# An earlier inverse of the softmax sums and an earlier spread of the factors in the last head of a cross-attention kernel

## The edit

On VectorE the second plane's low part moves behind the sums' inverse, and the third product's masking (`mixed(2)`) behind two normalisations. On SyncE the spread of the last head but one's factors is issued ahead of the loads of parts 3 and 4 of `wo`, where it was behind them. On ScalarE the third accumulator pair's high part moves ahead of the high part of `wo` 4. The low part of `wo` 4 moves from GpSimd to VectorE.

```diff
@@ SyncE, last block
-                if h == HKV - 1:
-                    spread_factors(HKV * NB - 2)
                 for i in range(2):
                     turn_probs(HKV * (NB - 1) + h, i)
...
-                elif h == 6:
+                if h < HKV - 1:
+                    spread_factors(HKV * (NB - 1) + h)
+                if h == HKV - 2:
                     load_wo(3)
                     load_wo(4)
-                if h < HKV - 2:
-                    spread_factors(HKV * (NB - 1) + h)
@@ ScalarE
                         act_acc_hi(act, 1)
                         act_wo_hi(act, 3)
+                        act_acc_hi(act, 2)
                         act_wo_hi(act, 4)
                     act_pt(act, h, 0)
...
-            act_acc_hi(act, 2)
             act_pt(act, 8 * NB - 1, 1)
@@ GpSimd
-                    for i in (2, 1, 4, 6):
+                    for i in (2, 1, 6):
                         wo_low(i)
@@ VectorE
                     plane_low(b, g, s, 0)
-                    plane_low(b, g, s, 1)
                     keep_sums(h, g, s)
                     dve.wait_ge(sums_kept, 2 * h + 2)
                     step(nc.vector.reciprocal(l_inv[:, :], l_run[:, :]), DVE_LINV)
-                    mixed(2)
+                    plane_low(b, g, s, 1)
                     sums()
                     acc_normalise(0)
                     acc_normalise(1)
+                    mixed(2)
                     acc_low(0)
...
             acc_low(2)
+            wo_low(4)
             wo_low(5)
```

## What the kernel has to compute

```python
q = (query @ wq)   # 32 heads of 128
k = (key @ wk)     # 8 heads of 128, each shared by 4 query heads
v = (value @ wv)
scores = jnp.einsum('bhqd,bhkd->bhqk', q, k) / scale
attn = jax.nn.softmax(scores + m[:, None, :, :], axis=-1)
out = jnp.einsum('bhqk,bhkd->bhqd', attn, v)
return out @ wo    # (32 * 128) x 512
```

## Baseline

| what | before |
|---|---|
| time, median of 3 runs (range) | 981.57 us (981.39 to 983.17) |
| profiled execution: its own time, span | 982.13 us, 980.3 us |
| PE, DVE, ACT, POOL busy in the span | 93%, 75%, 59%, 45% |
| spread of the inverse on PE (L821): idle before it, releaser | 1.97 us, DVE l_inv |
| accumulators' scale by the spread factors (L1408): idle before it, releaser | 1.6 us, DMA fac_all |
| last head's row of factors, issue to landing | 3.8 us |
| last part of `wo` (part 8), issue to landing | 8.0 us |
| first and last product of `project_out`, start | 879.37 us, 899.00 us |

### One profiled run, no edit

How to read it: one execution, slowest core, us unless ns; L and a number is a source line. 1 busy time by engine, 2 the same in 40 slices (tenths; PEclk the granted TensorE clock), 3 DMA queues, 4 the chain that set the end, 5 groups by cost and what they waited for, 6 DMA issues and landing times.

```text
span 980.3 us, 15253 instructions
## 1 busy us (share of the span) xinstructions
PE 908.8 (93%) x5057; PEld 806.3 (82%) x5057; DVE 733.1 (75%) x1368; ACT 579.7 (59%) x963; POOL 444.4 (45%) x375
## 2 busy tenths in 40 slices
PE   6999999999999999999999999999999999999500
PEld 5999999888888889888888888888888888867400
DVE  6576776687796777967788776878779678766777
ACT  2365556666666666756676666766666665674333
POOL 3664661455443455534455444355544357533000
PEclk9999999999999999999999999999999999999655
DMA  9578655664365644655556455476537668692000
GB/s 281 140 140 177 141 77 129 109 112 76 68 160 90 96 85 89 133 105 89 76 117 121 101 83 86 114 116 108 78 66 160 104 127 151 116 246 93 1 0 6
DMA packets 272733, 107.03 MB, mean 109 GB/s; under 512 B 219280, under 2 KB 264080, under 8 KB 272656
## 3 DMA queue, kind: packets, MB, share of 16 engines
q1 hardware_dynamic: 270544, 105.01, 55.1%
q10 hardware_dynamic: 2112, 1.05, 0.4%
HBM read 54.45 MB, written 0.19 MB: 56 GB/s over the span
## 4 chain that ended last, share of the span: by engine, by line
PE 87%; DVE 5%; ACT 3%; issue 2%; POOL 1%; DMA 1%; SPq 0%; DVEq 0%; ACTq 0%; POOLq 0%
PE p_kv L634 18%; PE p_kv L635 18%; PE p_kv L636 18%; PE p_o L636 5%; PE p_o L635 5%; PE p_o L634 5%; PE p_s L636 4%; PE p_s L635 4%; PE p_s L634 4%; DVE sx L1668 2%; PE p_f L706 2%; ACT sq L1182 2%; DMA stage<-in_wk 1%; PE p_kv L881 1%; PE p_kv L882 1%
## 5 line engine op out<-in xcount | busy, mean ns | idle before, releaser
L1228 POOL TENSOR_TENSOR rc<-rc,rs 128x512 f32<-128x512 f32 x112 | 160.5, 1433 | 370.1 <-DVE rs L1355 370.1
L1368 DVE SCALAR_TENSOR_TENSOR planes<-scores,planes 128x896 f16<-128x896 f32 x112 | 134.4, 1200 | 73.0 <-ACT planes L989 72.0
L634 PE MATMUL p_kv<-wv_hi,ct_hi 128*128 128x512 f32 (+1 forms) x448 | 163.4, 365 | 0.8 <-POOL wv_lo L1210 0.8
L635 PE MATMUL p_kv<-wv_lo,ct_hi 128*128 128x512 f32 (+1 forms) x448 | 163.3, 365 | 0.0
L636 PE MATMUL p_kv<-wv_hi,ct_lo 128*128 128x512 f32 (+1 forms) x448 | 162.3, 362 | 0.0
L1384 DVE CUSTOM_DVE_ANT_0 scores<-p_s,mask_sb,n_run 128x896 f32<-128x896 f32 x112 | 128.5, 1147 | 43.0 <-PE p_s L636 41.7
L634 PE MATMUL p_kv<-ct_hi,wk_hi 128*128 128x384 f32 (+1 forms) x440 | 160.4, 365 | 0.0
L636 PE MATMUL p_kv<-ct_hi,wk_lo 128*128 128x384 f32 (+1 forms) x440 | 159.6, 363 | 0.0
L635 PE MATMUL p_kv<-ct_lo,wk_hi 128*128 128x384 f32 (+1 forms) x440 | 159.5, 363 | 0.0
L972 ACT ACTIVATE pt_hi<-turned 128x896 fp32r<-128x896 f16 x112 | 105.9, 945 | 66.5 <-PE p_o L636 46.2
L1233 POOL TENSOR_TENSOR kt_lo<-rc,kt_hi 128x512 fp32r<-128x512 f32 x112 | 133.9, 1196 | 9.0
(11 more groups left out here) (198 smaller groups left out, 1765.2 us busy)
## 6 DMA issues: line engine op xcount, KB each, us to landing
ctx_raw<-in_ctxT SPq DMA_DIRECT2D x42, 256.0 KB, 5.8
stage<-in_wq SPq DMA_DIRECT2D x16, 512.0 KB, 6.7
fac_all<-fac_row SPq DMA_DIRECT2D x55, 128.0 KB, 4.2
turned<-planes SPq DMA_TRANSPOSE x224, 3.0
cos_sb<-in_cosT SPq DMA_DIRECT2D x7, 448.0 KB, 3.8
sin_sb<-in_sinT SPq DMA_DIRECT2D x7, 448.0 KB, 4.3
mask_sb<-in_mask SPq DMA_DIRECT2D x14, 224.0 KB, 3.8
stage<-in_wk SPq DMA_DIRECT2D x4, 512.0 KB, 5.4
```

The costliest lines, as they stand in the source:

```text
L634: nc.tensor.matmul(out, w_hi, x_hi, start=start, stop=False)
L635: nc.tensor.matmul(out, w_hi, x_lo, start=False, stop=False)
L1228: nc.gpsimd.tensor_tensor(rc[:, i // 2, f], rc[:, i // 2, f], rs[:, i // 2, f], ALU.add).then_inc(k_rotated, 1)
L1368: nc.vector.scalar_tensor_tensor(out=planes[:, i, 1, :], in0=scores[:, i, :], scalar=LIFT, in1=planes[:, i, 0, :], op0=ALU.mult, op1=ALU.s ...
```

## Forecast, written ahead of the run

The prediction took the output product's start and end to count: about 1.9 us from the earlier start, mostly eaten by the last part's later landing, leaving about 0.7 us. It forecast 980.9 us, range 979.3 to 982.8 us.

## On the chip

Run time stayed within half a per cent, up by 0.23%.

| what | before | after |
|---|---|---|
| time, median of 20 runs (range) | 981.51 us (980.51 to 983.63) | 983.93 us (982.75 to 986.61) |
| profiled execution: its own time, span | 982.13 us, 980.3 us | 986.61 us, 984.8 us |
| spread of the inverse on PE, start | 872.31 us | 870.99 us |
| first product of `project_out`, start | 879.37 us | 879.21 us |
| last product of `project_out`, start | 899.00 us | 903.56 us |

The ratio of the times is 1.0023, 95% interval 1.0016 to 1.0029: the change makes the kernel about 2.4 us slower.

The account below looks back on a forecast made before the run.

Parts of the forecast that it names:

- The inverse: Before the output product: sums and inverse fit VectorE's 1.10 us gap, so TensorE, idle 1.97 us, starts about 1.9 us earlier.
- The start of the output product: On TensorE after the inverse: the product starts about 1.9 us earlier too, at about 877.4 us.
- The delay of the transfers: SyncE's queue: loads of parts 3 and 4 wait behind the spread for its row, delaying all later transfers about 2 us.
- VectorE has slack there: End of output product: part 7's 3.53 us low part holds VectorE until 895.0 us; about 0.7 of 1.9 us gain remains.
- The strongest way to the other side: Loads lose the full 3.7 us of issue time, part 8 lands near 893.6 us; kernel takes about 983.0 us.
- What follows the product: Everything after the output product, 899.4 to 980.3 us, about 81 us, is untouched.

## Afterwards

### Why the prediction was wrong

The main cause of the 2.4 us is the spread of the factors ahead of the weights' loads: the loads go out 2.68 us later, the last head's third transpose lands 2.7 us later (19.8 us after VectorE's last masked scores, before 17.0), and VectorE comes to its last accumulators 31.19 us after those scores, where it took 28.80 us. The times below are counted from those scores, 866.16 us before and 866.97 us after, where the lines of the change begin.

With three plain copies in place of each transpose that stretch took 31.57 us in the unchanged order, 33.45 us with the spread's move alone, 33.67 us with the whole change, and 31.71 us with the whole change but the spread put back. By the times, as ratios to the kernel before, the move alone is clear of the unchanged order (1.0186, 1.0162 to 1.0209, against 1.0127, 1.0111 to 1.0142), though its profile has 1.49 us of lower clock in it; the other two touch (1.0155, 1.0135 to 1.0176, and 1.0134, 1.0116 to 1.0152), so it is the stretch that shows it. With one copy for each transpose the move alone cost only 0.41 us of the stretch: the loads went out 2.86 us later there too, but ScalarE came to the last head's probabilities 2.1 us after they had landed, so most of the delay was free. In the kernel with its transposes that slack was 0.4 us, and with three copies there was none.

- The inverse, forecast about 1.9 us earlier: right. It comes 2.13 us earlier (TensorE starts on it at 870.99 less 866.97 us, before at 872.31 less 866.16 us), and TensorE's 1.97 us pause ahead of it is gone.
- The start of the output product, forecast as much earlier: mis-sized. It gained 0.97 us (12.24 us after the last masked scores, before 13.21). Before, TensorE had no pause from the inverse to the product; its granted clock was 0.69, 0.50 and 0.95 in the three stretches of 2 us from 872 us, and the eight products of `w1` and `w2` took 4.85 us. In the changed kernel the clock stayed at 1.00, they took 3.60 us, and TensorE then waited for VectorE, 0.97, 0.63 and 0.50 us. The forecast had neither. VectorE was late because the accumulators' scale needs the spread factors, which land near 873.2 us even ahead of the loads, and then took 3.03 us (before 1.14 us; 0.42 us where GpSimd stood idle): GpSimd was splitting a part of the weights from 872.57 to 876.00 us.
- The delay of the transfers, forecast as about 2 us: a little small. Parts 3 and 4 go out 2.68 us later, the last head's second pair of transposes 2.40 us later, the last part 2.74 us later.
- "VectorE has slack there", with a low part of part 7 that lasts until 895.0 us whatever the transfers do, so that 0.7 us of the gain would be left: this is the step that failed, and the 0.7 us had no sum behind it. I followed the delay only along the last part of the weights, to ScalarE's high part of the last accumulators. The last head's transposes stand in the same queue behind the same loads. ScalarE waited 1.28 us for the third of them and did the high parts of parts 5 and 6 behind them; GpSimd's low part of part 6 started 2.42 us later for that; and VectorE's low part of part 7 ends 2.1 us after GpSimd's split, whenever that is. What I read as VectorE being slow and so having slack was a wait at the end of the very chain that the transfers feed. In the changed kernel with three copies and GpSimd's split cut to 16 columns, VectorE's split took 2.29 us and not 4.46 us.
- The strongest way to the other side, 983.0 us: near the measured 983.93 us, and from the right start, the loads' lost issue time; but it went by the last part's landing, which was not what the end waited for in the changed kernel.
- What follows the product, forecast as untouched: right, 80.86 us before and 80.81 us after from the product's end to the span's.

The new order on ScalarE costs too, but behind the larger wait. It idles 1.18 us there for the third accumulators. In the run where nothing covered that (the changed kernel with one copy for each transpose and the spread put back) the last accumulators started 30.06 us after the last masked scores, against 28.72 us in the unchanged order with such copies. So the spread alone is enough for nearly all of the loss, but putting it back in the changed kernel with its transposes, where ScalarE did not wait for them before, may still leave 1.1 to 1.3 us (2.39 less the 1.28 us wait, and 30.06 less 28.72); that is an estimate from these rows, and was not tried.

### What to carry to other kernels

On a queue that issues in order, a small transfer that waits for something holds back what stands behind it: before moving it forward, list every transfer behind it and who waits for each, not only the last one to land. An instruction that is much longer than its like elsewhere in the trace may be waiting for another engine, as it was here (4.45 us against 2.29), and is then a link of the path, not slack. An earlier start is worth what the end of the stage gives for it: here the inverse came 2.13 us earlier and the last accumulators 2.39 us later.

### What the runs showed of the hardware

In these traces VectorE's operations with both inputs in SBUF did not run beside GpSimd's splits; one that began under a split ended about its own length after it. The low part of part 7 ended 2.15 us after GpSimd's split before, 2.14 us after it in the changed kernel, and took 2.29 us with the split cut short; the accumulators' scale, 0.42 us by itself, ended 0.28 us after GpSimd's split of part 1 in the changed kernel (876.28 and 876.00 us). It holds the other way round too: GpSimd's split of part 6 began at 891.87 us under VectorE's low part of part 5 (890.45 to 892.74 us) and took 4.22 us, where the split of part 1, of the same size, took 3.43 us. So the three splits at the end, VectorE's of part 5, GpSimd's of part 6 and VectorE's of part 7, ran one after the other, before and after. A multiplication with one input in PSUM, started in the kernel before at 872.29 us within GpSimd's split (872.03 to 875.45 us), took its usual 0.69 us:

```profile
872.29 0.69 DVE L1477 TENSOR_TENSOR wk_f_lo<-p_kv,wk_f_hi 128x512 f32<-128x512 f32 x1
```

The Trainium skill says in "SBUF — State Buffer", section "Who interferes with whom", that a VectorE instruction with two SBUF inputs contends with a GpSimd instruction that reads SBUF; the same page's summary of rules for kernel authors says that the second of them to issue is blocked until the first is done. The trace agrees, by the 2.29 and 4.45 us and the 3.43 and 4.22 us above.

TensorE's clock was granted at 0.56 and 0.59 from 898 to 902 us of the changed kernel, so mostly at 1.2 GHz and not 2.4, after pauses of TensorE of 1.35, 1.24 and 1.29 us since 891 us; products of 0.39 us took 0.63 us. In the kernel before it was 1.00 there, after pauses of 0.77 and 1.28 us; but it had fallen to 0.69 and 0.50 from 872 to 876 us, after the one pause of 1.97 us for the inverse, which the changed kernel no longer has. The changed kernel with three copies, with pauses of 1.33, 1.23 and 1.29 us, kept 1.00 after them. So such pauses may or may not cost 1.35 us more; what decides it, no run here shows.
